# Position scores stored in two halves, and a new order of all stages

**Profiler page.** How to read it: one execution, slowest core, us unless ns; L and a number is a source line. 1 busy time by engine, 2 the same in 40 slices (tenths; PEclk the granted TensorE clock), 3 DMA queues, 4 the chain that set the end, 5 groups by cost and what they waited for, 6 DMA issues and landing times.

```text
span 256.4 us, 6292 instructions; the slowest of 8 cores (251.4 to 256.4 us)
## 1 busy us (share of the span) xinstructions
PE 229.4 (89%) x1977; PEld 174.5 (68%) x1977; DVE 201.2 (78%) x661; ACT 158.7 (62%) x559; POOL 113.8 (44%) x165
## 2 busy tenths in 40 slices
...
GB/s 80 223 128 134 133 168 236 95 17 88 135 213 114 167 173 81 215 167 246 229 201 173 184 165 205 125 124 127 139 109 0 3 4 41 3 0 0 4 3 42
DMA packets 37296, 30.08 MB, mean 117 GB/s; under 512 B 2960, under 2 KB 35984, under 8 KB 37136
## 3 DMA queue, kind: packets, MB, share of 16 engines
...
HBM read 19.18 MB, written 9.44 MB: 112 GB/s over the span
## 4 chain that ended last, share of the span: by engine, by line
PE 69%; ACT 9%; DMA 8%; issue 5%; DVE 4%; POOL 3%; SPq 1%; DVEq 0%; ACTq 0%
PE bank L793 16%; PE bank L814 15%; PE bank L620 6%; PE bank L720 5%; PE bank L711 5%; ACT probs L898 4%; PE bank L731 3%; PE bank L649 3%; DMA cross_weights<-in_cross_weights 3%; PE bank L694 3%; PE bank L746 3%; PE bank L683 2%; DMA keys_lo<-qk_parts 2%; DMA ctx_squares<-in_values 2%; DVE qk_parts L1070 1%
## 5 line engine op out<-in xcount | busy, mean ns | idle before, releaser
L1162 DVE SCALAR_TENSOR_TENSOR t<-bank,gate,t 128x256 f32<-128x256 f32 x124 | 51.8, 475 | 2.1 <-PE bank L814 2.1
L956 ACT ACTIVATE ctxT<-bank 128x512 f16<-128x512 f32 x32 | 19.1, 597 | 49.0 <-PE bank L793 32.4
L814 PE MATMUL bank<-vals_hi,ctxT 128*128 128x256 f16 x256 | 48.1, 273 | 0.1
L900 ACT ACTIVATE probs<-bank,neg_max 128x128 f32<-128x128 f32 x96 | 33.7, 367 | 3.4 <-DVE neg_max L1085 2.8
L814 PE MATMUL bank<-vals_lo,ctxT 128*128 128x256 f16 x128 | 34.9, 273 | 0.0
L1149 DVE SCALAR_TENSOR_TENSOR ctxT<-bank,ctxT 128x512 f16<-128x512 f32 x32 | 22.0, 688 | 10.2 <-ACT ctxT L956 9.9
L814 PEld LDWEIGHTS bank<-vals_hi,ctxT 128*128 128x128 f16 x256 | 25.1, 98 | 5.2 <-issue 2.1
L720 PE MATMUL bank<-shape_constants,probs 128*128 128x128 f32 x160 | 24.8, 278 | 1.7 <-ACT probs L898 1.4
L898 ACT ACTIVATE probs<-rel_shifted,neg_max 128x128 f32<-128x128 f32 x64 | 24.7, 395 | 0.0
L793 PE MATMUL bank<-x2T_hi,keys_hi 128*128 128x256 f16 x128 | 24.5, 273 | 0.0
L793 PE MATMUL bank<-x2T_lo,keys_hi 128*128 128x256 f16 x128 | 24.4, 273 | 0.0
...
## 6 DMA issues: line engine op xcount, KB each, us to landing
rel_scratch<-rel_rows SPq DMA_DIRECT2D x8, 512.0 KB, 3.6
rel_shifted<-rel_scratch SPq DMA_DIRECT2D x16, 256.0 KB, 4.5
rel_scratch<-cross_weights SPq DMA_DIRECT2D x8, 512.0 KB, 4.1
...
vals_staged<-in_values SPq DMA_DIRECT2D x12, 256.0 KB, 4.5
...
relative_weights<-in_relative_weights SPq DMA_DIRECT2D x2, 512.0 KB, 7.0
...
```

The lines of the kernel that those rows point to most:

```text
L814: ins = nc.tensor.matmul(banks[bank][:, t * D:(t + 1) * D], hT[q % 2][hp][:, j * width + t * P:j * width + (t + 1) * P], vals[vp][:, e, :] ...
L900: ins = nc.scalar.activation(pr[:, k % 2, i, :], banks[score_bank(k)][:, i * S:(i + 1) * S], ACT.Exp, bias=nmax[:, k % 2, i:i + 1], accum_ ...
L956: nc.scalar.activation(hT[q % 2][0], banks[hidden_bank(q)][:], ACT.Relu).then_inc(h_hi, 1)
L1162: nc.vector.scalar_tensor_tensor(acc[:, b], part, own, acc[:, b], ALU.mult, ALU.add).then_inc(y_added, 1)
```

**Starting point.**

- median of 3 runs: 256.19 us (255.58 to 256.67)
- the profiled execution's own time: 258.18 us
- its span on the slowest core (core 5): 256.4 us
- spans of the eight cores: 251.4 to 256.4 us
- busy: TensorE, VectorE, ScalarE, GpSimd: 229.4, 201.2, 158.7, 113.8 us
- moved by DMA: 30.08 MB, of which 9.44 MB written to HBM
- the chain that ended last: TensorE, ScalarE, DMA: 69%, 9%, 8% of the span

**Task.**

```python
x = x + tanh(g_xattn[0]) * cross_attention(norm(x), ctx)          # "cross", 16 heads
x = x + tanh(g_ffn[0])   * ragged_attention(norm(x))              # "ragged", 8 heads
x = x + tanh(g_xattn[1]) * (norm(x) * decayed_sum(ctx * ctx))
# the "relative" layer, on src = the norm of x:
p  = (pe @ wp).reshape(2*S - 1, H, HD)
ac = einsum('bihd,bjhd->bhij', q, k)
bd_full = einsum('bihd,phd->bhip', q, p)                          # a score for each position
rel = arange(S)[:, None] - arange(S)[None, :] + (S - 1)
bd = bd_full[:, :, arange(S)[:, None], rel]                       # row i takes 128 of the 255
att = softmax((ac + bd) * scale)
src = src + (att @ v) @ wo
x = x + tanh(g_ffn[1]) * (src + experts(norm(src)))               # 32 experts, the top 4 gated
```

**Change tried.**

`rel_store` sends two DMAs in place of one: rows 0 to 63 with columns 64 to 255, and rows 64 to 127 with columns 0 to 191. The semaphore of a store counts 32 in place of 16. All five lists of `ORDER` hold the same stages as before in another order; the list of SyncE is shown whole, of the others the parts around the same stages.

```diff
@@ store_rel, load_shifted, rel_copy
-                    sp.dma_start(rel_scratch[b, u].rearrange("h i r -> i h r"), relrows[u]).then_inc(rel_stored[u], 16)
+                    for rows, cols in ((slice(0, S // 2), slice(S // 2, RELP)), (slice(S // 2, S), slice(0, RELP - S // 2))):
+                        sp.dma_start(rel_scratch[b, u].rearrange("h i r -> i h r")[rows, :, cols], relrows[u][rows, :, cols]).then_inc(rel_stored[u], 16)
...
-                    sp.wait_ge(rel_stored[u], 16 * (b + 1))
+                    sp.wait_ge(rel_stored[u], 32 * (b + 1))
...
-                        act.wait_ge(rel_stored[u], 16 * b)
+                        act.wait_ge(rel_stored[u], 32 * b)
@@ ORDER, sp
-        place:0.0 fetch:0.0 place:0.1 fetch:1.0 place:1.0 stage:0.0 place:1.1 stage:1.0 place:2.0 fetch:2.0 place:2.1 fetch:3.0 place:3.0 fetch:4.0 place:3.1
-        stage:2.0 place:4.0 stage:3.0,4.0 place:5.0 fetch:5.0 stage:5.0,6.0,7.0 place:6.0 pos_store:0.0 pos_load:0.0 place:7.0 stage:8.0,9.0 rel_store:8.0,8.1
-        rel_load:8.0 rel_store:8.2 rel_load:8.1 rel_store:8.3 rel_load:8.2 rel_store:9.0 rel_load:8.3 rel_store:9.1 rel_load:9.0 rel_store:9.2 rel_load:9.1
-        rel_store:9.3 rel_load:9.2,9.3 fetch:6.0 stage:10.0,11.0,12.0,13.0 rel_store:10.0,10.1 rel_load:10.0 rel_store:10.2 rel_load:10.1 stage:14.0
-        rel_load:10.2 rel_store:10.3 rel_load:10.3 rel_store:11.0,11.1 rel_load:11.0,11.1 rel_store:11.2 rel_load:11.2 rel_store:11.3 rel_load:11.3 stage:15.0""",
+        place:0.0,0.1 fetch:0.0,1.0 stage:0.0 place:1.0,1.1 stage:1.0 fetch:2.0 place:2.0,2.1 stage:2.0 fetch:3.0 place:3.0 fetch:4.0 place:3.1 fetch:5.0
+        place:4.0 stage:3.0 place:5.0 stage:4.0,5.0,6.0 place:6.0 stage:7.0 pos_store:0.0 fetch:6.0 place:7.0 pos_load:0.0 stage:8.0,9.0 rel_store:8.0,8.1
+        rel_load:8.0 rel_store:8.2 rel_load:8.1 rel_store:8.3 rel_load:8.2 rel_store:9.0 rel_load:8.3 rel_store:9.1 rel_load:9.0 rel_store:9.2 rel_load:9.1
+        rel_store:9.3 rel_load:9.2,9.3 stage:10.0,11.0,12.0,13.0 rel_store:10.0 rel_load:10.0 rel_store:10.1,10.2 rel_load:10.1 rel_store:10.3
+        rel_load:10.2,10.3 stage:14.0 rel_store:11.0 rel_load:11.0 rel_store:11.1 rel_load:11.1 rel_store:11.2,11.3 rel_load:11.2,11.3 stage:15.0""",
@@ ORDER, pool (a part)
-        scale:2.1 split_low:1.1 rstd:6.0,6.1 scale_wq:2.0 scale:3.0,3.1 zero:6.0 split_low:2.0,2.1,3.0 bias:4.0 rstd:7.0 zero:7.0 scale:4.0 split_low:3.1
+        scale:2.0,2.1 rstd:6.0,6.1 scale_wq:2.0 split_low:2.0 zero:6.0 split_low:2.1 scale:3.0,3.1 split_low:3.0 rstd:7.0 zero:7.0 split_low:3.1 scale:4.0,4.1
@@ ORDER, pe (a part)
-        out:2.0 decayed:3.0 qk:5.0 scores:4.0 transpose:3.2 scores:4.1 inverse_T:3.0 transpose:3.3 values:3.0,3.1 v:4.0 values:3.2 transpose:4.0 input_T:6.0
+        scores:3.1 values:2.1 transpose:2.3,3.0 scores:3.2 v:3.0 input_T:5.0 values:2.2,2.3 scores:3.3 transpose:3.1 out:2.0 scores:4.0 qk:5.0 decayed:3.0
+        scores:4.1 transpose:3.2 values:3.0,3.1 inverse_T:3.0 transpose:3.3 values:3.2 transpose:4.0 v:4.0 values:3.3 input_T:6.0 transpose:4.1 scores:5.0
```

More of the change, by code:

```diff
@@ L149 @@
+        rel_load:10.2,10.3 stage:14.0 rel_store:11.0 rel_load:11.0 rel_store:11.1 rel_load:11.1 rel_store:11.2,11.3 rel_load:11.2,11.3 stage:15.0""",
     pool="""
-        clear:0.0 rstd:0.0,1.0,2.0 clear:1.0 rstd:3.0 bias:0.0 selectors:0.0 square:0.0 clear:2.0 scale:0.0 split_low:0.0 square:1.0 scale:0.1 split_low:0.1
-        square:2.0 scale:1.0 zero:4.0 scale:1.1 rstd:4.0,4.1 bias:1.0,2.0 scale_wq:1.0 bias:3.0 split_low:1.0 rstd:5.0,5.1 scale:2.0 zero:5.0 square:3.0
-        scale:2.1 split_low:1.1 rstd:6.0,6.1 scale_wq:2.0 scale:3.0,3.1 zero:6.0 split_low:2.0,2.1,3.0 bias:4.0 rstd:7.0 zero:7.0 scale:4.0 split_low:3.1
@@ L153 @@
[L153 to L156, removed]
@@ L157 @@
-        rstd:11.3 split_low:15.1""",
-    pe="""
[L159 to L163, removed]
-        out:2.0 decayed:3.0 qk:5.0 scores:4.0 transpose:3.2 scores:4.1 inverse_T:3.0 transpose:3.3 values:3.0,3.1 v:4.0 values:3.2 transpose:4.0 input_T:6.0
[L165 to L183, removed]
@@ L184 @@
-    act="""
[L185 to L193, removed]
-        stack_copy:9.3 exp:9.0 split_high:8.0 inverse_copy:8.0 exp:9.1 split_high:8.1 copy_pT:9.0 input_copy:10.0 split_high:9.0 exp:9.2,9.3 high:10.0
-        inverse_copy:9.0 split_high:9.1 expert_copy:8.0 stack_copy:10.0 rel_copy:10.0 stack_copy:10.1 rel_copy:10.1 router_exp:8.0 stack_copy:10.2
-        rel_copy:10.2 expert_copy:9.0 stack_copy:10.3 rel_copy:10.3 input_copy:11.0 router_exp:9.0 hid_high:0.0 rel_copy:10.4 split_high:10.0 rel_copy:10.5
-        hid_high:1.0 split_high:10.1 rel_copy:10.6 split_high:11.0 high:11.0 hid_high:2.0 split_high:11.1 rel_copy:10.7 stack_copy:11.0 hid_high:3.0
-        stack_copy:11.1 exp:10.0 rel_copy:11.0 hid_high:4.0 stack_copy:11.2 rel_copy:11.1 split_high:12.0 exp:10.1 hid_high:5.0 rel_copy:11.2 copy_pT:10.0
-        split_high:12.1,13.0 hid_high:6.0 rel_copy:11.3 exp:10.2,10.3 rel_copy:11.4 split_high:13.1 hid_high:7.0 stack_copy:11.3 rel_copy:11.5 split_high:14.0
-        hid_high:8.0 rel_copy:11.6 split_high:14.1 exp:11.0 rel_copy:11.7 inverse_copy:10.0 hid_high:9.0 exp:11.1 copy_pT:11.0 hid_high:10.0,11.0
-        exp:11.2,11.3 hid_high:12.0,13.0 inverse_copy:11.0 split_high:15.0 hid_high:14.0 expert_copy:10.0,11.0 hid_high:15.0 split_high:15.1 hid_high:16.0
-        router_exp:10.0,11.0 hid_high:17.0,18.0,19.0,20.0,21.0,22.0,23.0,24.0,25.0,26.0,27.0,28.0,29.0,30.0,31.0""",
@@ L203 @@
-    dve="""
-        norm:0.0,0.1 scale_queries:0.0 norm:1.0,1.1 low:0.0 norm:2.0,3.0,2.1 low:1.0 max:0.0 constants:0.0 norm:3.1 max:0.1 low:2.0 copy_pT:0.0 max:0.2
-        copy_v:0.0 max:0.3,1.0 copy_pT:0.2 inverses:0.0 max:1.1 copy_pT:0.3 low:3.0 max:1.2 heads:0.0 copy_pT:1.0 copy_v:1.0 max:1.3 update:0.0 max:2.0
-        norm:4.0 copy_pT:1.2 max:2.1 inverses:1.0 norm:4.1 max:2.2 norm:4.2 copy_pT:1.3 max:2.3 copy_pT:2.0 heads:1.0 copy_v:2.0 max:3.0 update:1.0 norm:5.0
-        inverses:2.0 max:3.1 copy_pT:2.2 norm:5.1 low:4.0 norm:5.2 copy_pT:2.3 copy_v:3.0 max:3.2 heads:2.0 max:3.3 update:2.0 norm:6.0 copy_pT:3.0
-        inverses:3.0 norm:6.1 low:5.0 max:4.0,4.1 copy_pT:3.2,3.3 norm:6.2 heads:3.0 copy_pT:4.1 copy_v:4.0 max:5.0 update:3.0 norm:7.0 inverses:4.0 max:5.1
-        norm:7.1 heads:4.0 low:6.0 update:4.0 norm:8.0,7.2 inverses:5.0 copy_v:5.0 norm:8.1 pos_low:0.0 copy_pT:5.1 norm:8.2 max:6.0 low:7.0 norm:8.3 max:6.1
-        heads:5.0 copy_v:6.0 update:5.0 norm:9.0 low:8.0 max:7.0 norm:9.1 inverses:6.0 norm:9.2 copy_v:7.0 norm:9.3 max:7.1 copy_v:8.0 copy_pT:6.1
-        inverses:7.0 low:9.0 max:8.0 heads:6.0 copy_pT:7.1 max:8.1 update:6.0 norm:10.0 heads:7.0 max:8.2 norm:10.1 update:7.0 copy_v:9.0 max:8.3
-        norm:10.2,11.0 max:9.0 copy_pT:8.1 inverses:8.0 copy_pT:8.2 max:9.1 copy_pT:8.3 norm:11.1,10.3 heads:8.0 max:9.2 copy_pT:9.1 max:9.3 update:8.0
-        copy_pT:9.2 inverses:9.0 source:8.0 copy_pT:9.3 low:10.0 heads:9.0 norm:11.2 update:9.0 expert_low:8.0 source:9.0 choose:8.0 norm:11.3 expert_low:9.0
-        hid_low:0.0 choose:9.0 hid_low:1.0 added:0.0,0.1 low:11.0 hid_low:2.0 max:10.0 added:1.0,1.1 hid_low:3.0 max:10.1 added:2.0,2.1 hid_low:4.0
-        added:3.0,3.1 max:10.2 hid_low:5.0 added:4.0,4.1 max:10.3 hid_low:6.0 copy_v:10.0 added:5.0 copy_pT:10.1 added:5.1 inverses:10.0 added:6.0 hid_low:7.0
-        added:6.1 copy_pT:10.2 max:11.0 hid_low:8.0 added:7.0 max:11.1 copy_pT:10.3 added:7.1,8.0 hid_low:9.0 added:8.1 max:11.2 added:9.0 heads:10.0
-        hid_low:10.0 added:9.1 copy_v:11.0 max:11.3 copy_pT:11.1 hid_low:11.0 added:10.0,10.1 update:10.0 hid_low:12.0 copy_pT:11.2 inverses:11.0 added:11.0
-        copy_pT:11.3 source:10.0 added:11.1 heads:11.0 hid_low:13.0 added:12.0 update:11.0 added:12.1 source:11.0 hid_low:14.0 added:13.0,13.1
-        expert_low:10.0,11.0 hid_low:15.0 added:14.0,14.1 hid_low:16.0 added:15.0,15.1 choose:10.0 hid_low:17.0 choose:11.0 hid_low:18.0 added:16.0,16.1
-        hid_low:19.0 added:17.0,17.1 hid_low:20.0 added:18.0,18.1,19.0 hid_low:21.0 added:19.1,20.0 hid_low:22.0 added:20.1,21.0 hid_low:23.0 added:21.1
-        hid_low:24.0 added:22.0,22.1,23.0 hid_low:25.0 added:23.1,24.0 hid_low:26.0 added:24.1,25.0,25.1 hid_low:27.0 added:26.0,26.1 hid_low:28.0
@@ new lines @@
+        clear:0.0 rstd:0.0,1.0 clear:1.0 rstd:2.0,3.0 clear:2.0 scale:0.0 bias:0.0,1.0,2.0 selectors:0.0 scale:0.1,1.0 bias:3.0 square:0.0 split_low:0.0
+        square:1.0,2.0,3.0 rstd:4.0,4.1 zero:4.0 scale_wq:1.0 scale:1.1 split_low:0.1 rstd:5.0,5.1 bias:4.0 split_low:1.0 zero:5.0 split_low:1.1 bias:5.0
+        scale:2.0,2.1 rstd:6.0,6.1 scale_wq:2.0 split_low:2.0 zero:6.0 split_low:2.1 scale:3.0,3.1 split_low:3.0 rstd:7.0 zero:7.0 split_low:3.1 scale:4.0,4.1
+        rstd:7.1,8.0,8.1 scale:5.0 rstd:8.2 scale:5.1 split_low:4.0,4.1,5.0 rstd:9.0 split_low:5.1 rstd:9.1,9.2 scale:6.0 split_low:6.0
@@ new lines @@
```

(49 more changed lines are left out.)

19 lines of the change are left out of this document (added).

**Estimate beforehand.** TensorE was taken as the limit from 150 us on, ScalarE between 100 and 125 us, with gaps before 100 us. From 256.2 us, 1.8 for earlier keys and 0.1 for halved stores gave 254.3 us, 8 in 10 between 250.8 and 258.2.

**Outcome.** New time over old: 1.0111, so slower.

The kernel after took a median of 259.15 us (256.94 to 263.21), the kernel before on the same chip 255.79 us (254.6 to 258.41). The ratio is 1.0111, with a 95% interval of 1.0086 to 1.0135: slower by 1.1%. The ratios here leave disturbed executions out, so they are a little nearer to one than the ratio of the medians.

What follows compares the result with a forecast made beforehand.

Steps and rivals of the forecast that it cites:

- The gain that was forecast: Keys of step 7 sent about 2.5 us sooner: 2.8 us gained on this core, about 1.8 us of the time.
- The store in halves: Relative layer's position scores: 384 KB stored in place of 512 KB, sixteen times; counted as 0 to 0.3 us gained.
- The price of the issues: On SyncE, the halved stores were to cost 16 more issues of about 0.36 us.
- The 0.2 us of VectorE's waiting: The only engine wait put down to the loads behind the position-score stores.
- Sending the keys of step 7: New list sends them ahead of the position table's load, about 2.5 us sooner, with 512 KB less in front.
- The 2.79 us: TensorE's idle time, standing until 94.15 us for the keys of step 7, expected to be saved.
- The 5.85 us to the landing: Time the keys of step 7 were said to take to land, from the last issue but one.
- The sum that comes later for the fourth chunk: TensorE frees the chunk's buffer later, behind a 2 us projection; taken as even with GpSimd's 2.2 us of work.
- The sum priced: The forecast total: 256.2 - 1.8 - 0.1, about 254.3 us.
- The other side: Later sum delays fourth chunk 2 to 3 us, then GpSimd's norms and TensorE's full stretch: 258.3 us; slower given 0.22.

**Why the prediction was wrong.**

The main cause of the measured 1.1% is the new order of the stages, not the store in halves. With the halved store alone in the old order the kernel took 1.0006 times the time before (0.9978 to 1.0033); with the new order alone and the store whole, 1.0054 (1.0014 to 1.0095), and the mean span of its cores, 254.3 us, is that of the kernel after, against 252.8 us before. The gain that was forecast, from keys sent sooner, did not come, because they were not sent sooner. Within the order one source of the loss is shown, a second is argued, and part stays open.

**A norm behind GpSimd's instruction border.** In the new order the last norm of the first relative step starts on VectorE about 0.2 us later against GpSimd's work than before, and so just misses the change between two of GpSimd's instructions. It takes 1.32 us in place of 0.42, and TensorE waits 1.50 us for it in place of 0.33, on all eight cores. With two of GpSimd's instructions exchanged, beside a move of one weight chunk that by itself had gained nothing, the norm took 0.41 us, and the kernel went from 1.0097 (1.0062 to 1.0131) to 1.0056 (1.0020 to 1.0091) of the time before. These intervals overlap, but the mean span of the cores fell by 1.0 +- 0.3 us, of the 1.4 us by which the kernel after stands over the kernel before. The opposite, one VectorE stage moved in the kernel before so that the border is missed, lengthened the norm to 1.21 us; the time then came to 1.0026 (0.9988 to 1.0063), which agrees in direction and is not clear of noise. The Trainium skill, page "SBUF — State Buffer", section "SBUF: two separate sides", says of the ports that VectorE and GpSimd share that they are "an exclusive lock, not a bandwidth split", held for a whole instruction; the trace agrees, the 1.32 us ending 0.15 us behind GpSimd's 1.15 us.

**Keys that land later.** With the new lists up to the position table TensorE waits longer for its placed keys: 1.6 to 3.1 us on the mean of the cores in four kernels with that part new, and 0.4 to 0.9 us in four with it old. A kernel with that part new and the old order behind it, and no border missed, took 1.0096 (1.0062 to 1.0131). Its slowest core had waited 7.3 us for keys and ended at 260.2 us, the others by 255.5. That the landings are the price of this part is argued from that and not shown: sending the third chunk of expert weights behind the keys again removed the wait at 47 us on all cores, and the time stayed at 1.0097.

**What stays open.** A kernel with the old lists up to the position table and the new ones behind them took 1.0065 (1.0032 to 1.0098) with no border missed. By the mean span both of these spliced kernels, 254.2 and 253.9 us, took longer than the one with both parts new and the border mended, 253.2. So their prices do not add up, and a cost of the joint itself is not excluded. With the border mended 0.3 us of mean span are left over the kernel before, but 0.56% of the time (0.20 to 0.91%). Which stages of the second part cost was not tried. TensorE's granted clock also averaged 0.980 of full speed in the kernel after, over the executions and cores compared, and 0.984 in the kernel before; how much of the loss goes with that was not separated.

Now point by point.

- *The store in halves is worth 0 to 0.3 us.* Not contradicted: the interval of the halves alone holds that gain, and a small loss as well. The price of the issues was too small: a half store's issue took 0.59 to 0.62 us in the median, in place of 0.36. Two such issues and a load of 4.49 us behind them stand in the chain that ended last in the kernel after, from 118.3 us on, so SyncE is not off the path there. The 0.2 us of VectorE's waiting was the figure of one core; the mean of the eight is 1.5 us, before and after.
- *Sending the keys of step 7, the last ragged step, ahead of the position table's load gets them out 2.5 us sooner and saves 2.8 us on the slowest core, 1.8 us of the time.* This is the step that failed. The keys were not held by that load but by VectorE, which works out their low half. In the kernel before this half was done at 86.24 us and the first key went out at 86.36; on six of the other seven cores SyncE stood idle for 0.7 us behind the load until the half was done. So the move could send them 0.12 us sooner on the slowest core. Counted from the start of the position table's projection the first key goes out after 9.04 us in the kernel after and 9.08 us before, on the mean of the cores. No core of the kernel after waits for these keys, but the move cannot be given that. They do land 0.8 us sooner, counted in the same way, without the load in flight ahead of them. TensorE, though, comes later by the longer norm just ahead: with that norm alone made long in the kernel before, and SyncE's list untouched, no core waited for them either, and with the border mended in the new order four of the eight cores wait again, 0.3 us on the mean of all, and the keys land only 0.2 us sooner. The size was off as well. The 2.79 us was one core in one execution, and that execution, at 258.18 us, was 2 us over the median. On the other seven cores the same wait was 0 to 1.1 us, and the mean of the eight 0.6 us. The 5.85 us to the landing ran from the last of the four issues, not from the last but one.
- *The sum that comes later for the fourth chunk, and GpSimd's work in the wait for it, are even.* Right. On the mean of the cores the sum that frees the buffer ends 3.0 us later (62.4 against 59.4 us) and the chunk lands 2.2 us later, but GpSimd has other work until then. Ahead of the next norm it is idle again on all eight cores, 0.25 to 2.36 us, and that norm is not late: it starts on GpSimd at 71.8 us, 72.1 before. The position table's projection starts at 76.2 us, 76.3 before.
- *All other differences of the lists were taken as nothing.* Wrong, and it set the sign. The sum priced one move in five lists that had all been rearranged; the waits that came did so in places that it had not looked at.
- *The other side, 258.3 us by a delay of the fourth chunk.* Near the time that came, by luck: the chunk did come 2.2 us later, and the next norm did not follow.
